# Sixteen attention heads: the column sums of the weighted probabilities by accumulating DMAs in two chains, the quantisation of the feed-forward weights spread over the heads

**Profiler page.** The page is one execution under the profiler, slowest core; times in us unless marked ns, Lnnn a source line. Parts: engine busy times, 40 slices in busy tenths (PEclk is TensorE's granted clock), DMA queues, the critical chain, the costliest instruction groups (busy, mean ns, idle before and its releaser), DMA issues.

```text
span 1459.3 us, 19811 instructions
## 1 busy us (share of the span) xinstructions
PE 1295.9 (89%) x6498; PEld 1004.1 (69%) x6498; DVE 1050.5 (72%) x2025; ACT 1125.3 (77%) x1534; POOL 1076.7 (74%) x385
## 2 busy tenths in 40 slices
PE   5779999999999999999999999999999999922997
PEld 4556777776767677776777676767677776612997
DVE  7776778786878777777777687768787777713863
ACT  3888979797979798888979797979798988601442
POOL 4594959595968779695959595959788685996543
PEclk9999999999999999999999999999999999975999
DMA  2100000000000000000000000000000000001001
GB/s 98 43 22 8 8 1 15 1 8 8 7 7 7 8 7 7 7 8 7 7 5 9 1 13 1 7 8 7 7 7 1 22 1 0 9 29 51 23 15 37
DMA packets 15972, 19.77 MB, mean 14 GB/s; under 512 B 1440, under 2 KB 11808, under 8 KB 15904
## 3 DMA queue, kind: packets, MB, share of 16 engines
q1 hardware_dynamic: 15904, 19.01, 4.1%
HBM read 16.91 MB, written 2.10 MB: 13 GB/s over the span
## 4 chain that ended last, share of the span: by engine, by line
PE 45%; ACT 21%; issue 13%; DVE 12%; POOL 8%; ACTq 0%; DMA 0%; POOLq 0%; DVEq 0%
PE ps_s L455 28%; PE ps_x L455 12%; ACT probs L731 9%; ACT probs L739 9%; DVE qmax L905 7%; PE ps_s L510 4%; POOL weighted_sum L382 3%; ACT v_hi L754 1%; ACT k_hi L701 1%; DVE negmax L909 1%; POOL tmp L366 1%; POOL tmp L367 1%; DVE stats L828 1%; PE ps_s L548 1%; POOL tmp L368 1%
## 5 line engine op out<-in xcount | busy, mean ns | idle before, releaser
L382 POOL TENSOR_TENSOR weighted_sum<-probs,weighted_sum 128x2048 f32<-128x2048 f32 x188 | 867.8, 4616 | 290.0 <-ACT probs L739 276.1
L905 DVE TENSOR_REDUCE qmax<-ps_s 128x1 f32<-128x1024 f32 x512 | 625.8, 1223 | 288.2 <-PE ps_s L455 276.7
L731 ACT ACTIVATE probs<-ps_s,negmax 128x1024 f32<-128x1024 f32 x512 | 567.0, 1118 | 163.4 <-DVE negmax L909 155.4
L455 PE MATMUL ps_s<-k_hi,q_hi 128*128 128x512 f32 x1024 | 422.5, 413 | 78.6 <-ACT probs L731 74.8
L455 PE MATMUL ps_s<-k_lo,q_hi 128*128 128x512 f32 x1024 | 401.6, 392 | 0.0
L455 PE MATMUL ps_s<-k_hi,q_lo 128*128 128x512 f32 x1024 | 401.4, 392 | 0.0
L739 ACT ACTIVATE probs<-probs,rinv 128x2048 f32<-128x2048 f32 x188 | 379.9, 2021 | 0.0
L455 PEld LDWEIGHTS ps_s<-k_hi,q_hi 128*128 128x128 f32 x1024 | 192.8, 188 | 199.2 <-ACT probs L731 134.4
L455 PEld LDWEIGHTS ps_s<-k_hi,q_lo 128*128 128x128 f32 x1024 | 192.9, 188 | 43.1
L455 PEld LDWEIGHTS ps_s<-k_lo,q_hi 128*128 128x128 f32 x1024 | 193.4, 189 | 32.0
L930 DVE SCALAR_TENSOR_TENSOR acc<-ps_x,c_col,acc 128x256 f32<-128x256 f32 x248 | 108.1, 478 | 1.4 <-PE ps_x L455 1.0
(11 more groups left out here) (125 smaller groups left out, 1691.9 us busy)
## 6 DMA issues: line engine op xcount, KB each, us to landing
wqk_raw<-in_w_qk SPq DMA_DIRECT2D x16, 256.0 KB, 2.6
ffn_raw<-in_w SPq DMA_DIRECT2D x16, 256.0 KB, 3.2
acc<-in_x SPq DMA_DIRECT2D x4, 512.0 KB, 5.7
wv_raw<-in_w_v SPq DMA_DIRECT2D x16, 128.0 KB, 2.0
wo_raw<-in_w_o SPq DMA_DIRECT2D x16, 128.0 KB, 2.0
x_stage<-in_x SPq DMA_DIRECT2D x4, 512.0 KB, 4.8
out<-acc SPq DMA_DIRECT2D x8, 256.0 KB, 2.1
b<-in_b SPq DMA_DIRECT2D x1, 128.0 KB, 6.6
```

Of the source, the lines that this page charges most:

```text
L382: pool.tensor_tensor(weighted_sum[:, :], probs[:, BUF[u], :], weighted_sum[:, :], ALU.add).then_inc(weighted_added, 1)
L455: ins = pe.matmul(ps, a, b, start=first and i == 0, stop=last and i == n - 1)
L731: act.activation(probs[:, BUF[r], j * PAIR:(j + 1) * PAIR], score_pair(r, j), ACT.Exp, bias=negmax[:, r % 2:r % 2 + 1], scale=1.0, accum_o ...
L905: dve.tensor_reduce(qmax[:, r % 2, j:j + 1], score_pair(r, j), AX_X, ALU.max).then_inc(qmax_done, 1)
```

**Starting point.**

- time, median of 3: 1462.01 us
- profiled execution: 1461.09 us, span 1459.3 us
- TensorE matmul busy: 1295.9 us (89%)
- TensorE weight load busy: 1004.1 us (69%)
- VectorE busy: 1050.5 us (72%)
- ScalarE busy: 1125.3 us (77%)
- GpSimd busy: 1076.7 us (74%)
- chain that ended last: PE 45%, ACT 21%, issue 13%, DVE 12%, POOL 8%
- DMA: 19.77 MB, mean 14 GB/s

**Computes.**

```python
x = L0_attn_x                                       # (1, 2048, 256) float32
# attention: 16 heads of 128, on the normalised x
qkv = layernorm(x) @ w_qkv                          # q, k, v of every head
probs = softmax(q @ k.T / sqrt(128))                # 2048 x 2048 a head
values = einsum('bhqk,bhkd->bhkd', probs, v)        # the query index is summed away:
                                                    # each v row times the column sum of probs
x = x + layernorm(values @ w_o)
# feed-forward, weights 256 x 1024 and 1024 x 256 made ternary
def bit_quant(w):
    scale = max(mean(abs(w)), 1e-8)
    t = clip(round(w / scale), -1, 1)
    return w + (t - w)
h = gelu(layernorm(x) @ bit_quant(w1).T + b1)
x = x + layernorm(h @ bit_quant(w2).T + b2)
```

**Modification.** There are now 7 buffers, and in each head but the last units 0 to 13 are scaled: the even ones by ScalarE, the odd ones by GpSimd. The first of each kind is written into `even_sum` or `odd_sum`, and each later one is added there by an accumulating DMA that GpSimd issues, one after the other in each chain. TensorE sums both tiles and units 14 and 15. In the last head units 0 to 7 are summed so, and units 8 to 15 go to TensorE. GpSimd quantises one piece in each head from the second on (the first piece 768 columns in two parts, the others 256 columns), stores it in DRAM, and the whole comes back by DMA during the last head.

```diff
 
-    PIECE_ORDER = list(range(2 * FFN_PIECES))
+    QP = BANK // 2
     CHUNK = 2 * P
     CHUNKS = TOKENS // CHUNK
 
     PAIR = 2 * BANK
     PAIRS = 3
     SUM_SLOT, TURN_SLOT = 1, 2
-    BUF = [0, 1, 2, 3, 4, 5, 0, 1, 2, 3, 4, 0, 1, 2, 3, 5]
-    BUFS = 6
-    SCALED = 13
-    SCALED_LAST = 9
-    ADDS = SCALED - 1
-    BY_PE = list(range(SCALED, UNITS))
-    BY_PE_LAST = list(range(SCALED_LAST, UNITS))
+    BUFS = 7
+    BUF = [2, 3, 4, 5, 6, 0, 1, 2, 3, 4, 5, 6, 0, 1, 4, 5]
+    BUF_LAST = [2, 3, 4, 5, 6, 2, 3, 4, 5, 6, 2, 3, 4, 5, 6, 2]
+
+    EVEN = [0, 2, 4, 6, 8, 10, 12]
+    ODD = [1, 3, 5, 7, 9, 11, 13]
+    BY_PE = [14, 15]
+    EVEN_LAST = [0, 2, 4, 6]
+    ODD_LAST = [1, 3, 5, 7]
+    BY_PE_LAST = list(range(8, UNITS))
+    SCALES = len(EVEN)
+    ADDS = SCALES - 1
+    GROUPS = 2 + len(BY_PE)
...
+    def before_in_buffer(r, last):
+        mine = BUF_LAST if last else BUF
         for d in range(1, UNITS + 1):
-            if BUF[(r - d) % UNITS] == BUF[r]:
-                return (r - d) % UNITS, r - d < 0
+            u = (r - d) % UNITS
+            if (mine if r >= d else BUF)[u] == mine[r]:
+                return u, r - d < 0
 
...
+
+        with nc.sbuf_tensor("probs", [P, BUFS, TOKENS], F32) as probs, \
+                nc.sbuf_tensor("even_sum", [P, TOKENS], F32) as even_sum, \
+                nc.sbuf_tensor("odd_sum", [P, TOKENS], F32) as odd_sum:
+            pass
         w2_hi = sb("w2_hi", [P, FT, HID], F32R)
         w2_lo = sb("w2_lo", [P, FT, HID], F32R)
-
-        with nc.sbuf_tensor("probs", [P, BUFS, TOKENS], F32) as probs, \
-                nc.sbuf_tensor("weighted_sum", [P, TOKENS], F32) as weighted_sum:
-            pass
         hidden = sb("hidden", [P, 2, TOKENS])
         hid_hi = sb("hid_hi", [P, 2, FT, CHUNK], F32R)
         hid_lo = sb("hid_lo", [P, 2, FT, CHUNK], F32R)
         x_stage = sb("x_stage", [P, 2, BT, HID])
+        quantised = sb("quantised", [P, 2, BANK], F32R)
         c_row = sb("c_row", [P, BANK])
         c_col = sb("c_col", [P, BANKS, BANKS])
...
-            with sp.Fori(2, HEADS) as h:
-                query_key_weights(h)
-                value_output_weights(h - 1)
+            def raw_weights(m, first, width, before):
+
+                need(sp, (w1_quantised, w2_quantised)[m], before)
+                sp.dma_start(ffn_raw[:, m, 0:width], w_columns[m][:, bass.ds(first, width)]).then_inc(piece_loaded[m], 16)
+
+            sp.wait_ge(abs_done, 2 * FFN_PIECES)
+            raw_weights(1, 0, BANK, 0)
+            raw_weights(0, 0, QP, 0)
+            with sp.Fori(1, HEADS // 2 - 1) as it:
+                query_key_weights(2 * it)
+                value_output_weights(2 * it - 1)
+                raw_weights(0, QP * it, QP, it)
+                query_key_weights(2 * it + 1)
+                value_output_weights(2 * it)
+                raw_weights(1, BANK - QP + QP * it, QP, it)
+            query_key_weights(LAST - 1)
+            value_output_weights(LAST - 2)
+            raw_weights(0, HC * DFF - QP, QP, HEADS // 2 - 1)
+            query_key_weights(LAST)
+            value_output_weights(LAST - 1)
             value_output_weights(LAST)
 
-            sp.wait_ge(abs_done, 2 * FFN_PIECES)
-            for i, piece in enumerate(PIECE_ORDER):
-                need(sp, piece_done, i - 1)
-                src = w1_pieces[piece] if piece < FFN_PIECES else w2_pieces[piece - FFN_PIECES]
-                sp.dma_start(ffn_raw[:, i % 2, :], src).then_inc(piece_loaded[i % 2], 16)
+            sp.wait_ge(quantised_stored, 16 * (HEADS - 1))
+            sp.wait_ge(s_ready, 2 * UNITS * LAST)
+            sp.dma_start(k_hi[:, 0, :].bitcast(F32), w_quantised[0][0]).then_inc(w1_loaded, 16)
+            sp.dma_start(k_lo[:, 0, :].bitcast(F32), w_quantised[0][1]).then_inc(w1_loaded, 16)
+            sp.wait_ge(c_added, LAST)
+            sp.dma_start(w2_hi[:, :, :].bitcast(F32).rearrange("p f d -> p (f d)"), w_quantised[1][0]).then_inc(w2_loaded, 16)
+            sp.dma_start(w2_lo[:, :, :].bitcast(F32).rearrange("p f d -> p (f d)"), w_quantised[1][1]).then_inc(w2_loaded, 16)
 
             for b in range(XB):
                 if b == 0:
-                    sp.wait_ge(weighted_read, HEADS)
+                    sp.wait_ge(odd_sum_read, HEADS)
                 need(sp, tr_ready, 2 * b - 2)
                 sp.dma_start(x_stage[:, b % 2, :, :], x_tiles[b]).then_inc(x_again[b % 2], 16)
...
+            def wait_apart(*waits):
+
+                waits = [(signal, count if isinstance(count, int) else pool.to_reg(count)) for signal, count in waits]
+                pool.wait_ge(const_made, 4)
+                for signal, count in waits:
+                    need(pool, signal, count)
+
+            def quantise(m, first, width, stored, before):
+
+                wait_apart((piece_loaded[m], 16 * (FFN_PIECES + 1) + 16 * before))
+                raw = ffn_raw[:, m, 0:width]
+                above, below = tmp[:, 0, 0:width], tmp[:, 1, 0:width]
+                hi, lo = quantised[:, 0, 0:width], quantised[:, 1, 0:width]
+                steps = 6 * stored
+
+                pool.tensor_scalar(above, raw, half_scale[:, m:m + 1], None, ALU.is_gt).then_inc(quant_step, 1)
+                pool.tensor_scalar(below, raw, neg_half_scale[:, m:m + 1], None, ALU.is_lt).then_inc(quant_step, 1)
+                pool.wait_ge(quant_step, steps + 2)
+                pool.tensor_tensor(above, above, below, ALU.subtract).then_inc(quant_step, 1)
+                pool.wait_ge(quant_step, steps + 3)
+                pool.tensor_tensor(above, above, raw, ALU.subtract).then_inc(quant_step, 1)
+                pool.wait_ge(quant_step, steps + 4)
+                pool.tensor_tensor(below, above, raw, ALU.add).then_inc(quant_step, 1)
+                wait_apart((quant_step, steps + 5), (quantised_stored, 16 * stored))
+                pool.tensor_copy(hi, below).then_inc(quant_step, 1)
+                pool.wait_ge(quant_step, steps + 6)
+                quantised_to_store = (w1_quantised, w2_quantised)[m]
+                pool.tensor_tensor(lo, below, hi.bitcast(F32), ALU.subtract).then_inc(quantised_to_store, 1)
+                wait_apart((quantised_to_store, before + 1))
+                pool.dma_start(w_quantised[m][:, :, bass.ds(first, width)].rearrange("l p n -> p l n"),
+                               quantised[:, :, 0:width].bitcast(F32)).then_inc(quantised_stored, 16)
+
+            def add_odd(h, u, buf):
+                i = ODD.index(u)
+                scaled, added = SCALES * h + i + 1, 16 * (ADDS * h + i - 1)
+                if i > 1:
+                    wait_apart((pool_scaled, scaled), (odd_added, added))
                 else:
-                    then(last)
-
-            def add_scaled(h, u):
-                pool.wait_ge(probs_scaled, SCALED * h + u + 1)
-                need(pool, weighted_added, ADDS * h + u - 1)
-                pool.tensor_tensor(weighted_sum[:, :], probs[:, BUF[u], :], weighted_sum[:, :],
-                                   ALU.add).then_inc(weighted_added, 1)
-
-            def head(h, par, last_but_one=False, last=False):
-                for u in range(1, SCALED_LAST if last else SCALED):
-                    add_scaled(h, u)
-                    if u == 2 and not (isinstance(h, int) and h == 0):
+                    wait_apart((pool_scaled, scaled))
+                pool.dma_start(odd_sum[:, :], probs[:, buf[u], :], accum_op=ALU.add).then_inc(odd_added, 16)
+
+            def add_even(h, u, buf):
+                i = EVEN.index(u)
+                scaled, added = SCALES * h + i + 1, 16 * (ADDS * h + i - 1)
+                if i > 1:
+                    wait_apart((act_scaled, scaled), (even_added, added))
+                else:
+                    wait_apart((act_scaled, scaled))
+                pool.dma_start(even_sum[:, :], probs[:, buf[u], :], accum_op=ALU.add).then_inc(even_added, 16)
+
+            def head(h, par, first=False, last_but_one=False, last=False, quantises=None):
+                buf = BUF_LAST if last else BUF
+                for u in ODD_LAST if last else ODD:
+                    if u == ODD[0]:
+                        wait_apart((rinv_ready, UNITS * h + u + 1), (odd_sum_read, h))
+                    else:
+                        wait_apart((rinv_ready, UNITS * h + u + 1))
+                    pool.tensor_scalar(odd_sum[:, :] if u == ODD[0] else probs[:, buf[u], :], probs[:, buf[u], :],
+                                       rinv[:, u % RING:u % RING + 1], 1.0, ALU.mult, ALU.mult).then_inc(pool_scaled, 1)
+                    if u != ODD[0]:
+                        add_odd(h, u, buf)
+                        add_even(h, u - 1, buf)
+                    if u == 3 and not first:
                         pool.wait_ge(c_added, h)
                         split_value_output(h, par)
-                    if u == 8 and not (last_but_one or last):
+                    if u == 7 and quantises:
+                        quantises()
```

(131 more changed lines are left out.)

**After the run.** Change in run time: +10.1%.

The kernel takes 1609.07 us (median of 4 runs, 1606.96 to 1609.57) against 1462.1 us before: ratio 1.1005, 95% interval 1.0988 to 1.1021. It is slower by 147 us. The forecast was 1405 us, 1375 to 1450 us.

What follows compares the result with a forecast made beforehand. TensorE was taken to bound the heads and GpSimd's quantising the part after. 1462 - 47 (wait) - 2 (clock) - 10 (heads) + 2 (last head) = 1405 us, 8 times in 10 between 1375 and 1450 us.

Steps and rivals of the forecast that it cites:

- The part after the heads, minus 49 us for the lifted wait and the clock, plus 2 us for the last head: After the heads: no quantising, minus 47 us, clock 1 to 3 us more; last head: two more TensorE sums, plus 2 us.
- Fifteen heads, minus 10 us: In the heads: ScalarE loses 12 us a head, but TensorE bounds, so only 5 to 15 us gained for all heads.
- GpSimd's new work fits in a head of 78 us: GpSimd in a head: scalings 44 us, half a piece 4.7, splitting about 5, leaving 24 us for issuing twelve DMAs.
- The rival: DMA engines in the heads: accumulation costs double, 76 us a head; head about 88 us, time about 1560 us; slower: 0.13.
- The sum of unit 13 comes late and may hold up the column sums: In the heads: unit 13's sum arrives later than unit 12's did, perhaps delaying column sums some microseconds in a few heads.
- the gain of 10 us that the forecast took from ScalarE's lighter load: In the heads: ScalarE loses 6 of 13 scalings of 2.02 us; 5 to 15 us of TensorE's 60 idle ones counted.
- priced the scaling by the comparison: GpSimd in the heads: a scaling at the comparison's pace, 1.57 us for 512 columns, takes 6.3 us; seven, 44 us a head.

**Why the prediction was wrong.**

The change made the kernel 10% slower (1609 us against 1462) where 4% faster was forecast. Main cause: each accumulating DMA of 1.05 MB fills all sixteen DMA engines for 5.2 us, and the exponential of unit 15 must wait for the one of unit 10, five units back, because it takes its buffer. In one head of the trace 57.4 us pass from the first accumulation's issue (696.20 us) to that exponential (753.65 us); ten accumulations, that of unit 10 the tenth, are 52 us of this at 5.2 each. To the first accumulation of the next head (784.96 us) pass 31.3 us more: 88.8 us, where a head took 77.9 before. The fifteen heads took 90.3 us each. With nothing changed but the two last entries of the buffer map, so that the wait came one unit earlier, the kernel took 1681.4 us; with units 12 and 13 on the tensor engine, so that only ten accumulations a head were left, 1630.1 us, and with the same ten accumulations and a map that asks for that buffer two units later 1482.3 us. The second cause is the quantising in the heads, 4.2 us a head: with the old quantisation behind the heads and the new sums a head took 86.1 us and the kernel 1578.8.

Point by point:

- *The part after the heads, minus 49 us for the lifted wait and the clock, plus 2 us for the last head.* Nearly right. The 47.4 us wait for GpSimd fell to 0.57 us and the part from the sums on from 182.0 to 139.0 us, 43 us less. The clock in the 63 us behind the sums was 0.92 and not 0.63. From the sums to the norm's first step behind the deviation 46.7 us were saved, and from there to the end the kernel took 3.7 us longer, for a reason that no run shows. The last head up to its sums took 4 us more.
- *Fifteen heads, minus 10 us.* This step failed: they grew by 186 us. It reckoned with a head bounded by TensorE, and with the sums of work of ScalarE and GpSimd, which did fall. What the head now waits for is in none of them: TensorE's idle time between 150 and 1240 us rose from 60 to 174 us. The buffer that an accumulation holds was not followed to the unit that asks for it.
- *GpSimd's new work fits in a head of 78 us.* As a sum it fits with much to spare: a scaling of 128x2048 took 2.0 us and not 6.3, and the issue of an accumulation lasts 0.9 us, where 2 were left for it, so GpSimd is busy for 38% of the span. But its queue is in order. For the time of a piece in the middle of a head it neither adds nor issues, and a head grew by 4.2 us with the new sums (86.1 to 90.3) and by 4.6 us with the old ones (77.9 to 82.5): the new quantisation alone made the kernel 1.3% slower, 1482.0 us, though it takes 46 us from the part behind the heads. Put at the start of the head, where GpSimd had waited 18 us for work, the same piece cost under 1 us (87.0 against 86.1 us).
- *The rival: accumulating costs the DMA engines double, a head 88 us, 1560 us in all.* The price was nearly right: 61.3% of 1574.3 us for 186 accumulations are 5.2 us each, and a plain copy of the same bytes took at most 35.8% of 1446.6 us over 186, 2.8 us. That is a factor of 1.9. The rival's sum was wrong: 12 x 5.2 us are 62 us, not 76, and would fit into 78 us if the engines had the whole head. They have not; they stand empty for 20 us in it. That its 88 us a head came near the measured 90.3 is therefore luck, and its time, 1560 us, was 49 us short. The chance given to this side, 0.13, was too low for an operation that no row of before had priced.
- *The sum of unit 13 comes late and may hold up the column sums.* Not seen: ScalarE's waits for the finished column sums, from 150 to 1240 us, were 15.6 us before and 13.7 after, and taking the last two accumulations away made no head shorter.

That the bytes and not a fixed price for each DMA fill the engines shows with half of the columns in each accumulation and the other half left out: 1434.4 us, a head 79.1 us, at the same number of DMAs and packets. With plain copies in place of the accumulations, so that units 0 to 13 were not summed, it was 1449.2 us and 79.8 us. Even then no head was shorter than before, though ScalarE had 12 us less to do in each: its waits for the row maxima grew instead (from 600 to 1200 us they were 63.4 us before and 160.2 us with the halved accumulations). So the gain of 10 us that the forecast took from ScalarE's lighter load did not come either. Both kernels still quantised in the heads, and whether it would have come without that is open.

The clock takes a part of each stall: over the 13.3 us around TensorE's wait of 10.5 us the granted clock was 0.77 on average, and it was 0.50, the lower level of 1.2 GHz, for the next 4 us, in which a matmul of 512 columns took 0.63 us instead of 0.39.

The Trainium skill, "DMA: Bandwidth & Descriptors", section "Anatomy of one DMA — SWDGE (gpsimd) path", fits a DMA issued by GpSimd by 2.0 us and its bytes at 436 GB/s. For 1.05 MB that would be 4.4 us, an estimate from the page. The plain copies of the odd units, each ahead of an even unit's copy in the queue, landed 4.6 us after their issue, and by this the trace agrees. The even units' copies, issued right behind them, landed after 6.7 us, and the accumulations after 9.2 and 9.9 us with two in flight, so the fit does not carry over to those.

**What to carry to other kernels.**

Price an accumulating DMA before building on it: here it cost the engines 1.9 times a copy of the same bytes, 5.2 us for 1.05 MB. When an addition moves to a slower or later place, follow each buffer from the end of that addition to the unit that takes it again. Here the five units from unit 10 to unit 15 set the pace, and exchanging two entries of the map cost 5 us a head. An engine's idle sum says nothing of where work may be put in its queue: the same piece cost 4 us in the middle of a head and 1 us at its start.

**What the runs showed of the hardware.**

- All sixteen DMA engines together moved 199 GB/s of accumulations within SBUF at a share of 0.96 (window 697 to 765 us); plain copies of the same shape moved 199 GB/s at a share of 0.52. The input loads moved 73 GB/s at 0.22, which would be 332 GB/s in full, an estimate from the two.
- GpSimd scales 128x2048 by a value a row in 2.0 us, while it adds two tiles of that size in 4.6 us and compares 128x512 with a scalar in 1.57 us. I had priced the scaling by the comparison and was off by a factor of three. The Trainium skill, "GPSIMD Engine Reference", section "Elementwise — side-by-side cycle accounting", puts two-input operations at about 2.6 cycles an element, because both operands share one read port; by this rule the trace agrees, since the one-input scaling takes 0.43 of the add's time. The comparison has one input as well and takes three times as long an element as the scaling; why is not shown.
- The record of an issue on GpSimd lasts 0.86 us for an accumulating DMA and 0.53 us for a plain copy of the same shape (medians, even units). The next instruction starts about as soon behind either, 0.57 and 0.55 us after the issue began, but behind an accumulating one it takes longer: the first step of splitting 128x256 weights 1.27 us and not 0.63 (medians).
